# Softmax sums turned over by DMA instead of by a shuffle and wide reciprocals, in a fused cross-attention and mixture-of-experts kernel

## What was changed

The sums are now part of the copied output in `attn`. SyncE sends them to DRAM, and back as 112 rows of 8; VectorE inverts those with one instruction; SyncE sends the result to DRAM and back, each group's row broadcast to 32 partitions. The end of a batch has two later steps instead of three: the reciprocal at chunk 4 and the product at chunk 8. The copy from `qs` to `qb` is a DMA as well. The last batch ends as before, on VectorE.

```diff
-END_STEPS, COPY_STEP = (2, 3, 4), 5
+END_STEPS = (4, 8)
...
             def part(b, i, p, now=False, nxt=False, turn=False, kv=False, end=False):
                 if now and kv:
                     load_ctx(b + 3, (p + 3) % 2)
+                if nxt:
+                    copy_q(b + 1, (p + 1) % 2, now)
+                if now and end:
+                    spread_sums(b - 1)
                 for t in range(3 if kv else 0):
...
+            def copy_q(b, p, now):
+
+                sync.wait_ge(qs_done, b + 1)
+                if now:
+                    sync.wait_ge(st_ready, NC * (b - 1) + 1)
+                sync.dma_start(qb[p][:, :], qs[p][:, :]).then_inc(qb_in, 16)
+
+            def spread_sums(b):
+
+                sync.wait_ge(o_done, b + 2)
+                sync.dma_start(row(sum_rows, b).rearrange("o (g j q) -> (o g) j q", g=G, j=J),
+                               attn[DH:128:32, :, bass.ds(b * NQ, NQ)]).then_inc(sums_out, 16)
+                sync.wait_ge(sums_out, 16 * (b + 1))
+                sync.dma_start(sums[:, :], row(sum_rows, b).rearrange("o (i e) -> (o i) e", e=8)).then_inc(sums_in, 16)
+                sync.wait_ge(rec_done, b + 1)
+                sync.dma_start(row(rec_rows, b).rearrange("o (i e) -> (o i) e", e=8), recs[:, :]).then_inc(rec_out, 16)
+                sync.wait_ge(rec_out, 16 * (b + 1))
+                sync.dma_start(srec, row(rec_rows, b).rearrange("o (g n) -> (o g) n", g=G).unsqueeze(1)
+                               .to_broadcast([G, 32, 224])).then_inc(rec_in, 16)
...
             def finish(b, n):
 
+                o = attn[:, :, bass.ds(b * NQ, NQ)]
                 if n == 0:
                     dve.wait_ge(pv_ready, b + 1)
-                    nc.vector.tensor_copy(attn[:, :, bass.ds(b * NQ, NQ)],
-                                          obk[:, 0:224].rearrange("p (j q) -> p j q", j=J)).then_inc(norm_step, 1)
-                    nc.vector.stream_shuffle(ssum, obk[:, 0:224], UP).then_inc(o_done, 1)
-                elif n < 3:
-                    if n == 1:
-                        dve.wait_ge(o_done, b + 2)
-                    c = slice((n - 1) * 112, n * 112)
-                    nc.vector.reciprocal(srec[:, c], ssum[:, c]).then_inc(norm_step, 1)
+                    nc.vector.tensor_copy(o, obk[:, 0:224].rearrange("p (j q) -> p j q", j=J)).then_inc(o_done, 1)
+                elif n == 1:
+                    dve.wait_ge(sums_in, 16 * (b + 1))
+                    nc.vector.reciprocal(recs[:, :], sums[:, :]).then_inc(rec_done, 1)
                 else:
-                    o = attn[:, :, bass.ds(b * NQ, NQ)]
-                    dve.wait_ge(norm_step, 4 * b + 3)
+                    dve.wait_ge(rec_in, 16 * (b + 1))
                     nc.vector.tensor_tensor(o, o, srec.rearrange("p (j q) -> p j q", j=J), ALU.mult) \
                         .then_inc(norm_step, 1)
...
-                    elif w[0] == "qb":
-
-                        dve.wait_ge(qs_done, bn + 1)
-                        if now:
-                            dve.wait_ge(st_ready, NC * b + 1)
-                        nc.vector.tensor_copy(qb[(p + 1) % 2][:, :], qs[(p + 1) % 2][:, :]).then_inc(qb_done, 1)
```

More of the change, by code:

```diff
@@ L50, in batch_order @@
 def batch_order():
-    cost = {"st": 36, "pv": 41, "kv": 64, "vt": 22, "last": 41, "mx": 15, "qb": 0, "o": 0, "cx": 0}
+    cost = {"st": 36, "pv": 41, "kv": 64, "vt": 22, "last": 41, "mx": 15, "o": 0, "cx": 0}
     work = []
@@ L67, in batch_order @@
             work.append(("o", END_STEPS.index(c) + 1))
-        if c == COPY_STEP:
-            work.append(("qb",))
         if c in KV_STEPS:
@@ L185, in build @@
         nparts = sb("nparts", [TQ, 2 * G, 3], BF16, att)
+        sums = sb("sums", [TQ, 8], F32, att)
+        recs = sb("recs", [TQ, 8], F32, att)
         maskin = probs[0][:, :].bitcast(U8)[0:B, 0:NK]
@@ L245, in build @@
         mask_bias = nc.dram_tensor("mask_bias", (B, NK), BF16, kind="Internal").ap()
+        sum_rows = nc.dram_tensor("sum_rows", (B, QH), F32, kind="Internal").ap()
+        rec_rows = nc.dram_tensor("rec_rows", (B, QH), F32, kind="Internal").ap()
         alive_row = nc.dram_tensor("alive_row", (B, 1), F32, kind="Internal").ap()
@@ L285, in build @@
         qs_done = sem("qs_done")
-        qb_done = sem("qb_done")
+        qb_in = sem("qb_in")
         qmax_done = sem("qmax_done")
@@ L291, in build @@
         o_done = sem("o_done")
+        sums_out = sem("sums_out")
+        sums_in = sem("sums_in")
+        rec_done = sem("rec_done")
+        rec_out = sem("rec_out")
+        rec_in = sem("rec_in")
         norm_step = sem("norm_step")
@@ L342, in included @@
         def included(now, nxt, turn, kv, end):
-            has = {"st": now, "pv": now, "u": nxt, "qb": nxt, "mx": nxt, "kv": kv, "cx": kv, "last": end, "o": end}
+            has = {"st": now, "pv": now, "u": nxt, "mx": nxt, "kv": kv, "cx": kv, "last": end, "o": end}
             return [w for w in ORDER if (turn if w == ("vt", 2) else kv if w[0] == "vt" else has[w[0]])]
@@ L453, in _ @@
             sync.dma_start(resid[:, :, :], x_tr.rearrange("(h p) t -> p h t", p=128)).then_inc(resid_in, 16)
-            sync.wait_ge(norm_step, 4 * B)
+            sync.wait_ge(norm_step, B)
             sync.dma_start(sel[:, :], c_sel).then_inc(sel_in, 16)
@@ L642, in turn_shares @@
                 mm.then_inc(ct_ready, 1)
-            pe.wait_ge(norm_step, 4 * B)
+            pe.wait_ge(norm_step, B)
             project_out(0)
@@ L907, in part @@
                         pool.wait_ge(st_ready, NC * b + 1)
-                        pool.wait_ge(qb_done, b + 1)
+                        pool.wait_ge(qb_in, 16 * (b + 1))
                         take_q(b + 2, p)
@@ L1050, in minus_max @@
                 dve.wait_ge(nmaxT_ready, b + 1)
-                dve.wait_ge(qb_done, b + 1)
+                dve.wait_ge(qb_in, 16 * (b + 1))
                 nc.vector.tensor_copy(qb[p][EXTRA:EXTRA + 3, :], sbkb[EXTRA:EXTRA + 3, 0:QH]) \
@@ L1055, in finish, with finish_last @@
             def finish(b, n):
+                o = attn[:, :, bass.ds(b * NQ, NQ)]
                 if n == 0:
                     dve.wait_ge(pv_ready, b + 1)
-                    nc.vector.tensor_copy(attn[:, :, bass.ds(b * NQ, NQ)],
-                                          obk[:, 0:224].rearrange("p (j q) -> p j q", j=J)).then_inc(norm_step, 1)
-                    nc.vector.stream_shuffle(ssum, obk[:, 0:224], UP).then_inc(o_done, 1)
-                elif n < 3:
-                    if n == 1:
-                        dve.wait_ge(o_done, b + 2)
-                    c = slice((n - 1) * 112, n * 112)
-                    nc.vector.reciprocal(srec[:, c], ssum[:, c]).then_inc(norm_step, 1)
-                else:
-                    o = attn[:, :, bass.ds(b * NQ, NQ)]
-                    dve.wait_ge(norm_step, 4 * b + 3)
+                    nc.vector.tensor_copy(o, obk[:, 0:224].rearrange("p (j q) -> p j q", j=J)).then_inc(o_done, 1)
+                elif n == 1:
+                    dve.wait_ge(sums_in, 16 * (b + 1))
+                    nc.vector.reciprocal(recs[:, :], sums[:, :]).then_inc(rec_done, 1)
+                else:
+                    dve.wait_ge(rec_in, 16 * (b + 1))
                     nc.vector.tensor_tensor(o, o, srec.rearrange("p (j q) -> p j q", j=J), ALU.mult) \
                         .then_inc(norm_step, 1)
+            def finish_last(b):
+                o = attn[:, :, b * NQ:b * NQ + NQ]
+                dve.wait_ge(pv_ready, b + 1)
+                dve.wait_ge(norm_step, b)
+                nc.vector.tensor_copy(o, obk[:, 0:224].rearrange("p (j q) -> p j q", j=J)).then_inc(o_done, 1)
+                last = own(nc.vector.stream_shuffle(ssum, obk[:, 0:224], UP))
+                for c in (slice(0, 112), slice(112, 224)):
+                    dve.wait_ge(vec, last)
+                    nc.vector.reciprocal(srec[:, c], ssum[:, c]).then_inc(rec_done, 1)
+                dve.wait_ge(o_done, b + 2)
+                dve.wait_ge(rec_done, b + 2)
+                nc.vector.tensor_tensor(o, o, srec.rearrange("p (j q) -> p j q", j=J), ALU.mult) \
+                    .then_inc(norm_step, 1)
             def part(b, i, p, now=False, nxt=False, turn=False, kv=False, end=False):
@@ L1080, in part @@
                                                 ALU.max).then_inc(max_done, 1)
-                    elif w[0] == "qb":
-                        dve.wait_ge(qs_done, bn + 1)
-                        if now:
-                            dve.wait_ge(st_ready, NC * b + 1)
-                        nc.vector.tensor_copy(qb[(p + 1) % 2][:, :], qs[(p + 1) % 2][:, :]).then_inc(qb_done, 1)
                     elif w[0] == "mx":
                         minus_max(bn, (p + 1) % 2)
-                    elif w[0] == "o":
+                    elif w[0] == "o" and now:
                         finish(b - 1, w[1])
             over_batches(dve, part)
+            finish_last(B - 1)
             dve.wait_ge(resid_in, 16)
```

## What the kernel has to compute

```python
Q = (layernorm(x) @ Wq) / sqrt(16)          # (32, 56, 16 heads, 16)
K, V = ctx @ Wk, ctx @ Wv                   # (32, 1500, 4 groups, 16)
scores = Q K^T + slope[head] * (key - query); masked keys get -max
out = softmax(scores) @ V                   # the sum of the exponentials divides each row
x = x + out @ Wo
x = x + moe(layernorm(x))                   # 32 experts, top 6, and a shared one
```

## Where the time went without the edit

| | before |
|---|---|
| time, median of 3 | 1386.18 us (1383.39 to 1386.23) |
| profiled execution | 1382.79 us, span 1381.1 us |
| busy share of the span | PE 91%, VectorE 74%, GpSimd 61%, ScalarE 53% |
| chain of waits, by engine | PE 75%, DVE 8%, DMA 6% |
| maxima (112x512 and 112x476), window 400 to 500 us | 98 of them, 675 and 651 ns each |
| stream shuffle of the sums, same window | 4, 404 ns each |
| copy of qs to qb, same window | 4, 376 ns each |
| product of output and reciprocal, same window | 4, 602 ns each |
| DMA traffic, same window | 47.7% of 16 engines' time |

### Its profile

The page is one execution under the profiler, slowest core; times in us unless marked ns, Lnnn a source line. Parts: engine busy times, 40 slices in busy tenths (PEclk is TensorE's granted clock), DMA queues, the critical chain, the costliest instruction groups (busy, mean ns, idle before and its releaser), DMA issues.

```text
span 1381.1 us, 27336 instructions
## 1 busy us (share of the span) xinstructions
PE 1260.5 (91%) x8836; PEld 836.6 (61%) x8836; DVE 1023.9 (74%) x1835; ACT 738.4 (53%) x1182; POOL 841.3 (61%) x655
## 2 busy tenths in 40 slices
PE   2705999999999999999999999996999999999998
PEld 1401555555555555555555555446888888888886
DVE  8404787878788787877878788657777777777776
ACT  2501677777677777767676777624333333333332
POOL 5301677787777778777777877104555555555454
PEclk9855999999999999999999999996999999999999
DMA  7795254544445454444545445720000000000000
GB/s 209 167 140 122 56 154 120 156 124 139 135 122 157 117 156 124 126 147 120 156 117 159 122 119 154 295 104 1 1 1 0 14 1 1 13 0 0 13 0 13
DMA packets 80198, 133.72 MB, mean 97 GB/s; under 512 B 9694, under 2 KB 68862, under 8 KB 79359
## 3 DMA queue, kind: packets, MB, share of 16 engines
q1 hardware_dynamic: 80164, 133.28, 35.1%
HBM read 110.12 MB, written 23.12 MB: 96 GB/s over the span
## 4 chain that ended last, share of the span: by engine, by line
PE 75%; DVE 8%; DMA 6%; issue 4%; ACT 4%; SPq 1%; POOL 1%; ACTq 0%; POOLq 0%; DVEq 0%
PE stp L690 18%; PE sbk L512 13%; PE obk L497 11%; PE misc L524 9%; PE stp L484 7%; PE obk L676 5%; PE misc L676 4%; DVE maxp L1079 4%; PE misc L534 3%; ACT probs L728 2%; DMA q_parts<-attn 2%; PE stp L596 2%; DMA qst<-q_parts 2%; PE sbk L693 2%; DMA alive_row<-some 1%
## 5 line engine op out<-in xcount | busy, mean ns | idle before, releaser
L1079 DVE TENSOR_REDUCE maxp<-sbk 112x1 f32<-112x512 f32 (+1 forms) x768 | 487.6, 668 | 118.2 <-PE sbk L512 113.5
L728 ACT ACTIVATE probs<-stp 128x896 f32<-128x896 f32 (+1 forms) x384 | 352.1, 918 | 66.9 <-PE stp L484 64.1
L512 PE MATMUL sbk<-kst,qs 109*112 109x512 bf16 (+1 forms) x768 | 305.8, 404 | 56.1 <-POOL qs L870 46.5
L879 POOL TENSOR_TENSOR cxp<-kvin,cxp 128x1024 fp32r<-128x1024 f32 (+1 forms) x96 | 223.5, 2328 | 107.2 <-ACT cxp L754 106.9
L690 PE MATMUL stp<-x2parts,wgup 128*128 (+1 forms) x1248 | 275.0, 369 | 0.7 <-issue 0.7
L946 POOL TENSOR_TENSOR wgup<-wmoe,wgup 128x512 fp32r<-128x512 f32 x106 | 136.7, 1290 | 195.4 <-ACT wgup L817 195.4
L690 PEld LDWEIGHTS stp<-x2parts,wgup 128*128 128x128 f32 x1248 | 235.6, 189 | 22.8 <-issue 1.0
L497 PE MATMUL obk<-probs,vaug 128*32 128x224 f32 (+1 forms) x3072 | 225.3, 365 | 2.4 <-ACT probs L728 0.4
L512 PEld LDWEIGHTS sbk<-kst,qs 109*112 109x112 bf16 x768 | 99.2, 129 | 194.9 <-DVE maxp L1079 117.0
L484 PE MATMUL stp<-qb,kst 109*128 109x224 bf16 (+1 forms) x1536 | 212.5, 261 | 0.7 <-DVE qb L1052 0.7
L524 PE MATMUL misc<-cxp,wkvp 128*128 128x512 f32 (+1 forms) x576 | 194.8, 449 | 20.1 <-POOL cxp L915 16.9
(11 more groups left out here) (123 smaller groups left out, 1388.9 us busy)
## 6 DMA issues: line engine op xcount, KB each, us to landing
kvin<-ctx_tr SPq DMA_DIRECT2D x33, 1500.0 KB, 6.3
kst<-k_parts SPq DMA_DIRECT2D x64, 192.0 KB
k_parts<-kparts SPq DMA_DIRECT2D x64, 128.0 KB, 3.1
kst<-k_parts SPq DMA_DIRECT2D x64, 128.0 KB
kst<-k_parts SPq DMA_DIRECT2D x32, 178.5 KB
qst<-q_parts SPq DMA_DIRECT2D x12, 448.0 KB, 15.1
wmoe<-w_moe SPq DMA_DIRECT2D x2, 2688.0 KB, 20.7
wmoe<-w_moe SPq DMA_DIRECT2D x2, 2304.0 KB, 14.8
```

The lines of the kernel that those rows point to most:

```text
L512: pe.matmul(sbk[u % 2][0:TQ, 0:ks], qs[n][:, q * TQ:q * TQ + TQ], kst[n][:, q // 2, k0:k0 + ks], start=True, stop=True).then_inc(s_ready, 1)
L728: nc.scalar.activation(probs[c % 2][0:ks, :].rearrange("k (a n) -> k a n", a=2), stp[c % 2][0:ks, :, 0:448], ACT.Exp).then_inc(exp_done, 1)
L879: nc.gpsimd.tensor_tensor(dst[1][:, :, 0:ks], src, dst[0][:, :, 0:ks], ALU.subtract) \
L1079: nc.vector.tensor_reduce(maxp[:, q, t:t + 1], sbk[w[1] % 2][0:TQ, 0:THIRD[t][1]], AX_X, ALU.max).then_inc(max_done, 1)
```

## Forecast, written ahead of the run

VectorE and TensorE, working in step, were taken to wait for sums behind the context load in SyncE's queue: 29 batches times 7.5 us make 218 us, 1386 + 218 = 1604 us, 8 times in 10 between 1510 and 1690.

## Timing with the edit

Change in run time: +39.8%.

The changed kernel takes 1936.03 us (1934.66 to 1938.63, four runs) against 1384.88 us (1383.39 to 1386.23) for the kernel before: a ratio of 1.398, with a 95% interval of 1.396 to 1.400. It is 551 us slower, where 218 us were forecast. The profiled execution has a span of 1933.1 us.

The account below looks back on a forecast made before the run.

Parts of the forecast that it names:

- when the first hop of the sums lands: In SyncE's queue, the sums' first transfer lands with the context load issued at 462.29, at about 468.9; the second at 470.9.
- The order of the queue: SyncE's transfers go in order, so small ones land with the context load; if they pass it, wait 4 us, time 1510 us.
- VectorE's wait stops TensorE: In the attention stage TensorE can run ahead of the waiting VectorE by two banks only, so 7 to 7.7 us a batch stay lost.
- The loss of 7 to 7.7 us a batch: VectorE waits some 8 us for the sums; its next maximum moves from 463.43 to about 471.1, in 29 batches.
- the clock: TensorE's clock may fall in the gaps of the attention stage; the time is then above 1650 us; no separate chance given.
- VectorE's saving: Reciprocals, shuffle and copy leave VectorE, about 2.3 us a batch; by itself at most some 20 to 40 us.
- The other side: Sums arrive before VectorE wants them, and its freed 2.3 us a batch make 1360 us; chance of faster 0.04.

## Review

### Why the prediction was wrong

The forecast was 1604 us, 1510 to 1690, and 1936 us were measured; the direction was right, the size not.

- **The main cause.** The copy of `qs` to `qb`, a DMA of 109 rows, ran on about one of 16 DMA engines (a busy share of 0.07), at 25 GB/s for 7.8 us, between the context load and the first of the transfers that carry the sums (their first hop) in SyncE's one queue. VectorE waited 16.1 us a batch for the sums. With the copy put back on VectorE alone the kernel took 1682 us, and with the same copy cut into 96 and 13 rows 1698 us: 238 to 254 of the 551 us are this copy. The context load ahead of the sums is next: with the copy on VectorE and the sums sent before the load, the kernel took 1560 us, 122 us less. The remaining 176 us are what is left of the change, and were not taken apart by a run. In that last kernel the four hops take 6.1 us of SyncE's queue (615.16 to 621.27), VectorE still waits 4.2 us a batch, and SyncE's round of 28.8 us, nearly without a gap, is longer than the 23.8 us of a batch before. The three parts are those of this order of undoing. The copy's DMA alone in the kernel before costs 190 us: there it delays the write of the keys, and VectorE waits 2.4 us a batch for the copy itself.
- **The step that failed: when the first hop of the sums lands.** The prediction let it land with the context load, 6.6 us after that load is issued ("The first hop of the sums then lands at about 468.9", for a load issued at 462.29). The second transfer of that queue, the copy, stands in the diff between them and had no term in the sum. The first hop landed 14.7 us after the load's issue (636.46 to 651.14). With the copy away it was 6.1 us, close to what the step said. Of the 333 us by which the forecast was short, the copy is 254.
- **The order of the queue: right.** A small transfer does not pass the 1.5 MB load. The hop's 1.8 us with nothing ahead became about 5.3 us behind the load. The Trainium skill, "DMA: Bandwidth & Descriptors", section "Queues, rings and completion order", says that each DMA engine takes the descriptors of one ring in order; the traces agree. The comparison from which the prediction drew this was loose: it set the 4.6 us from the issue of a key write to the loads that wait for it against 2.0 us to the landing of a single write. With no context load ahead, the same interval in the kernel before is 3.1 us (472.86 to 475.93).
- **VectorE's wait stops TensorE: right.** TensorE stood still for 16.02 us in the batch where VectorE waited 16.44 us. It could not work ahead.
- **The loss of 7 to 7.7 us a batch, for the sums alone: too small.** The wait was right, 8 us forecast and 7.6 measured with the copy on VectorE, but a batch then took 33.4 us (164.4 to 1165.8 us, 30 intervals), 9.5 us more than before. That kernel is 298 us slower than the kernel before, where 218 were forecast; these 80 us are the rest of the miss. Part of them is the clock, which the prediction named only as a risk. After the gap TensorE starts at a granted clock of 0.50, that is 1.2 instead of 2.4 GHz. The chain of waits of the changed kernel (start and duration in us) shows it:

```profile
653.54 0.68 PE sbk L544
654.22 0.75 PE stp L516 x4
...
655.39 1.28 PE misc L556 x3
...
660.47 0.34 PE sbk L544
660.80 0.38 PE stp L516 x4
...
664.50 0.66 PE misc L556 x3
```

  The same three groups take 2.71 us after the gap and 1.38 us later in the batch, so 1.3 us go in these alone. With the copy on VectorE, TensorE was busy for 3.77 us between 616 and 620 us of the span, at a granted clock of 0.50; by the ratio of 2.71 to 1.38 an estimate of the loss there is 1.9 us, the size of what the wait leaves unexplained. Over the attention stage the mean granted clock was 0.79 after (100 to 1460 us) and 0.97 before (100 to 860 us). The Trainium skill, "TensorE: Matmul & The Clock Gate", Part 1, lists the idle engine at 1.2 GHz, and the trace agrees with its 0.50. That the clock is all of the missing 2 us was not tried.
- **VectorE's saving: right in size for the instructions that went, and worth nothing.** The wide reciprocals (53.7 us in all), the shuffle (13.0) and the copy (12.1) gave way to the small reciprocals and one ordinary end of a batch (8.3): 70.5 us, or the 2.3 us a batch of the forecast. VectorE's busy time fell by only 46.2 us: the maxima, for one, took 10.1 us longer (497.7 instead of 487.6 us), and the rest of the difference is not explained. TensorE was already busy nearly all the time, and the wait that replaced the work, 498.3 us, is seven times what went.
- **The other side** (the sums arrive before VectorE wants them, and the kernel gets faster, 1360 us) never came near: even with nothing ahead of them the sums came 4.2 us too late.

### What to carry to other kernels

Before work is moved from an engine to a DMA, write down the queue that will carry it: what stands ahead of it, when its issuer reaches it, and who stands behind it; each hop through DRAM is a landing that the issuer waits out. Price every transfer of the diff, also the one that nobody waits for soon, by its row count: one copy of 109 rows (7.8 us) cost more than a load of 1.5 MB (6.5 us). An engine that is freed but not the bottleneck gains nothing; a new wait within the fixed order of two engines that work in step was paid in full here, and again in TensorE's clock.

### What was not expected of the hardware

The transfer issued behind the one-engine copy held SyncE itself: its issue took 5.04 us for the sums' hop, and 4.96 to 5.13 us for the two key writes when the copy's DMA was alone in the kernel before, against 0.68 us and 1.24 us without that copy ahead. In one batch of the changed kernel the issue ended at 643.2 us, about when the context load had landed (643.0 us). Why an issue is held there was not tried; in that batch it ended 8 us before the hop landed (651.1 us), so the held issue alone does not account for the hop's late landing.

The price of the copy's rows is the other surprise: 195,328 bytes at 25 GB/s on one engine, beside 420 GB/s for the load ahead of it, and no such stretch once the same rows went as 96 and 13.
